# One pipeline of 72 slots instead of a loop over groups and a loop over pairs

## The diff under test

The two loops become one of 75 steps over a sequence of 72 slots: groups 0 to 3, then the pairs, with groups 4 to 7 after pairs 25, 33, 41 and 49. Everything that was indexed by unit is now indexed by slot. C of the late groups is projected into the bank that also holds the gated transposes; a third projection bank is used for the first seven slots. The dt product is one fp32 product of the unsplit operands, and dt comes from eight operations on VectorE, ahead of its first convolution, with a tanh in place of the reciprocal. x comes in one load. The loads of the cumulative rows stand at slot 2 and at slot 7.

```diff
+TOK_LAG, LOAD_LAG, FIRST = 3, 6, 4
+def sequence():
+    units = list(range(FIRST))
+    for j in range(PAIRS):
+        units.append(G + j)
+        if j % PPG == 1 and FIRST <= j // PPG + 1 < G:
+            units.append(j // PPG + 1)
+    return units
+STEPS = UNITS + TOK_LAG
...
     def ps_proj_of(t):
+        return (ps_proj[0], ps_proj[1], ps_off)[t % 3] if t < FIRST + TOK_LAG else ps_proj[t % 2]
+    def ps_c_of(gi):
+        return (ps_misc, ps_out)[gi % 2] if gi < FIRST else ps_misc
...
# sync (loads)
-        for k in range(KD):
-            sp.dma_start(xs[:, k, :], xT[:, k, :]).then_inc(ld_x[k], 16)
+        sp.dma_start(xs[:, :, :], xT).then_inc(ld_x, 16)
...
-        for m in range(RAW, G - 1):
-            load_w(m)
-        sp.wait_ge(scan_done, NCH)
-        sp.dma_start(cum_dram, cumT[:, OWN:S]).then_inc(st_cum, 16)
-        sp.wait_ge(st_cum, 16)
-        sp.wait_ge(x_lo_done, KD)
-        load_cum(0)
-        sp.wait_ge(ln_done, 1)
-        sp.wait_ge(ratio_done, 1)
-        sp.wait_ge(pos_done, 1)
-        load_cum(1)
-        for m in range(G - 1, G + RAW + 1):
-            load_w(m)
...
         for i in range(STEPS):
+            if i == 2:
+                sp.wait_ge(scan_done, NCH)
+                sp.dma_start(cum_dram, cumT[:, OWN:S]).then_inc(st_cum, 16)
+                sp.wait_ge(st_cum, 16)
+                sp.wait_ge(x_lo_done, KD)
+                load_cum(0)
+            if i + RAW + 1 < UNITS:
+                load_w(i + RAW + 1)
...
+            if i == slot(0) + TOK_LAG:
...
+                load_cum(1)
...
# scalar
-            act.wait_ge(ld_x[k], 16)
...
         split_hi(0)
+        split_hi(1)
...
         nc.scalar.activation(u_exp, ab, ACT.Exp, scale=-1.0).then_inc(u_done, 1)
+        nc.scalar.activation(tanh_t, ab, ACT.Tanh, scale=0.5).then_inc(tanh_done, 1)
         nc.scalar.activation(a_exp, dtp[:, 1:2], ACT.Exp).then_inc(a_exp_done, 1)
-        split_hi(1)
         act.wait_ge(w_done, 1)
         nc.scalar.activation(lnw, w1p, ACT.Ln).then_inc(ln_done, 1)
...
# vector, ahead of the loop
-        nc.vector.reciprocal(u_exp, w1p).then_inc(inv_done, 1)
-        dve.wait_ge(inv_done, 1)
-        nc.vector.tensor_tensor(corr, corr, u_exp, ALU.mult).then_inc(ratio_done, 1)
-        nc.vector.tensor_scalar(pos, z, 0.0, None, ALU.max).then_inc(pos_done, 1)
-        conv_taps(0)
-        c_taps(0)
+        dve.wait_ge(tanh_done, 1)
+        nc.vector.scalar_tensor_tensor(out=corr, in0=tanh_t, scalar=1.0, in1=corr, op0=ALU.add,
+                                       op1=ALU.mult).then_inc(share_done, 1)
...
+        dve.wait_ge(ln_done, 1)
+        nc.vector.scalar_tensor_tensor(out=lnw, in0=corr, scalar=-0.5, in1=lnw, op0=ALU.mult, op1=ALU.add).then_inc(l1p_done, 1)
...
+            nc.vector.tensor_tensor_scan(cumT[:, ch], one_row[:, ch], adt[:, ch], 0.0, ALU.mult, ALU.add).then_inc(scan_done, 1)
...
# gpsimd
-        for m in range(G + 2):
-            split_lo(m)
-            if m == 1:
...
-                nc.gpsimd.tensor_tensor(lnw, lnw, corr, ALU.subtract).then_inc(l1p_done, 1)
...
+            if i + 2 < UNITS:
+                split_lo(i + 2)
+            if i == FIRST - 1:
+                for k in range(HPG // 4):
+                    first_diffs(k)
...
# tensor
         def project_c(gi):
+            if quads_before(t, GT_LAG):
+                pe.wait_ge(gT_done, quads_before(t, GT_LAG))
...
         def transpose_gated(part):
+            if part < QUADS:
+                pe.wait_ge(cconv_done, sum(SLOT[gi] < slot(QP * part + QP - 1) + GT_LAG for gi in range(G)))
...
-        pe.wait_ge(wdt_lo_done, 1)
+        pe.wait_ge(ld_wdt, 16)
+        pe.wait_ge(ld_x, 16)
         for k in range(KD):
-            pe.wait_ge(x_lo_done, k + 1)
-            last = mm3(nc, ps_diag[:, :], blk(wdt_hi, 0, k), blk(wdt_lo, 0, k), x_hi[:, k, :], x_lo[:, k, :],
-                       k == 0, k == KD - 1)
+            last = nc.tensor.matmul(ps_dt[:, :], wdt_raw[:, k * P:(k + 1) * P], xs[:, k, :], start=k == 0, stop=k == KD - 1)
...
+        for i in range(STEPS):
+            j, gi = pair_of(i, TOK_LAG), group_of(i, TOK_LAG)
+            if j is not None:
+                to_tokens(j)
+            if gi is not None and gi >= FIRST:
+                c_dot_b(gi)
+            if i < UNITS:
+                project(i)
+                if SEQ[i] < G:
+                    project_c(SEQ[i])
+                else:
+                    gate_slice(SEQ[i] - G)
```

More of the change, by code:

```diff
@@ L47, with slot @@
 RAW, SPLIT, WO, CONV = 3, 3, 6, 4
-TOK_LAG, OUT_LAG = 3, 10
-STEPS = PAIRS + TOK_LAG
-EARLY, MIDDLE, BURST = 16, 24, 4
[L51 to L55, removed]
+TOK_LAG, LOAD_LAG, FIRST = 3, 6, 4
[6 more added lines that the diff above has]
+    return units
+SEQ = sequence()
+SLOT = {m: t for t, m in enumerate(SEQ)}
+def slot(j):
+    return SLOT[G + j]
+STEPS = UNITS + TOK_LAG
+EARLY, MIDDLE, BURST = 16, 24, 4
+EXP_SLOTS = [FIRST] + [slot(PPG * gi - 1) for gi in range(1, G)]
+F_SLOTS = [i for i in range(FIRST + 1, UNITS) if i + 2 not in EXP_SLOTS][:3 * FU]
+SUM_STEP = F_SLOTS[-1] + 3
 FORM_FIRST = SUM_STEP + 3
+UNITS_AT = 38
 def mm3(nc, dst, st_hi, st_lo, mv_hi, mv_lo, first, last):
@@ L132, in build_all @@
     z, ab, u_exp, w1p = (scores_flat[1][:, i * S:(i + 1) * S] for i in range(4))
-    lnw, corr, pos, dtT = (x_tok2[:, i * S:(i + 1) * S] for i in range(4))
+    lnw, corr, tanh_t, dtT = (x_tok2[:, i * S:(i + 1) * S] for i in range(4))
     adt, cumT, dec, wT = (x_tok2[:, i * S:(i + 1) * S] for i in range(4, 8))
@@ L190, in norm_w, with tap_params @@
         return par[:, j, TAPS + 1:TAPS + 2]
-    def tap_params(m):
+    def tap_params(t):
+        m = SEQ[t]
         return bcp[:, m, 0, :] if m < G else par[:, m - G, 0:TAPS + 1]
@@ L213, in wo_raw_at, with group_of, pair_of, out_step @@
         return wo_raw[j % WO][:, :] if j < LAST else w_raw3[:, (j - LAST) * HID:(j - LAST + 1) * HID]
[L216 to L219, removed]
-    def out_at(i):
[L223 to L228, removed]
+    Y_LAG = TOK_LAG + 1
+    SQ_LAG = GT_LAG = Y_LAG + 1
+    EVICT_LAG = GT_LAG + 1
+    MS_LAG = SQ_LAG + 1
+    RS_LAG = MS_LAG + 1
+    ADD_LAG = GT_LAG + 2 + QP
+    HALF_STEP = slot(PAIRS - QP // 2) + TOK_LAG
+    def group_of(i, lag):
+        return SEQ[i - lag] if 0 <= i - lag < UNITS and SEQ[i - lag] < G else None
+    def pair_of(i, lag):
+        return SEQ[i - lag] - G if 0 <= i - lag < UNITS and SEQ[i - lag] >= G else None
+    def out_step(j):
+        return slot(j // QP * QP + QP - 1) + GT_LAG + 2 + j % QP
+    LAST_OUT = max(j for j in range(PAIRS) if out_step(j) < UNITS) + 1
+    def out_at(i):
+        if i < UNITS:
+            return [j for j in range(LAST_OUT) if out_step(j) == i]
+        return {UNITS: [LAST_OUT, LAST_OUT + 1], STEPS - 1: [PAIRS - PPG + 1]}.get(i, [])
+    def loads_at(i):
+        if i < UNITS:
+            return [j for j in (pair_of(i, LOAD_LAG),) if j is not None]
+        return [j for j in (LAST_LOAD + 2 * (i - UNITS), LAST_LOAD + 2 * (i - UNITS) + 1) if j < PAIRS]
+    LAST_LOAD = PAIRS - LOAD_LAG
+    def ps_proj_of(t):
+        return (ps_proj[0], ps_proj[1], ps_off)[t % 3] if t < FIRST + TOK_LAG else ps_proj[t % 2]
+    def ps_c_of(gi):
+        return (ps_misc, ps_out)[gi % 2] if gi < FIRST else ps_misc
     def part_of(j):
@@ L249, in f_unit, with quad_at, group_at, scores_at @@
     def f_unit(i):
-        return F_STEPS.index(i) if i in F_STEPS else None
+        return F_SLOTS.index(i) if i in F_SLOTS else None
     done_tiles = [FN * (n + 1) // P for n in range(FC)]
     tiles = [(done_tiles[n - 1] if n else 0, done_tiles[n]) for n in range(FC)]
[L255 to L270, removed]
+    def quad_at(i, lag):
+        return next((q for q in range(QUADS) if slot(QP * q + QP - 1) + lag == i), None)
+    def group_at(i, lag):
+        return next((gi for gi in range(G) if slot(PPG * gi + PPG - 1) + lag == i), None)
+    def scores_at(i, lag):
+        gi = group_at(i, lag)
+        return gi + 1 if gi is not None and gi + 1 < G else None
+    def quads_before(i, lag):
+        return sum(slot(QP * q + QP - 1) + lag < i for q in range(QUADS))
     block = ctx.enter_context(nc.Block())
@@ L275, in _, with load_w @@
     def _(sp):
[L276 to L279, removed]
+        def load_w(t):
+            if t >= RAW:
+                sp.wait_ge(w_lo_done, t - RAW + 1)
+            sp.dma_start(w_raw[t % RAW], w_tiles[SEQ[t]]).then_inc(ld_w[t % RAW], 16)
         def load_wo(j):
@@ L337, in _ @@
                 load_f(f_unit(i))
[L338 to L342, removed]
+            if i == slot(0) + TOK_LAG:
+                sp.wait_ge(ln_done, 1)
+                sp.wait_ge(lost_done, 1)
+                sp.wait_ge(tanh_done, 1)
+                sp.wait_ge(sp_done, 1)
+                load_cum(1)
+            gi = group_at(i, TOK_LAG + 1)
+            if gi is not None and gi + 2 < G:
+                load_cum(gi + 2)
```

(149 more changed lines are left out.)

207 lines of the change are left out of this document (72 added, 135 removed).

## The program it belongs to

```python
proj = einsum('bsd,ed->bse', x, in_proj_w)        # gate | hBC | dt;  b 2, s 512, d 512
hBC = silu(conv4(hBC) + conv_b)                   # hs: 128 heads x 64;  B, C: 8 groups x 128 each
dt = clip(softplus(dt + dt_bias), 0, 100)         # one value per token and head
A_cum = cumsum(dt * -exp(A_log)) within chunks of 128
Y = (C . B) * exp(differences of A_cum) @ (hs * dt)   # over the own and all earlier chunks
g = (Y + hs * D) * silu(gate)
out = (g * rsqrt(mean of g*g over a group + EPS)) * norm_w @ out_proj_w.T
x = layernorm(x + out)
W = mean_w + mean(|w - mean_w|) * sign(w - mean_w)    # for w1, w3, w2
x = layernorm(x + (silu(x @ W1.T) * (x @ W3.T)) @ W2.T)
```

## Where the time went without the edit

| | before |
|---|---|
| median of three runs | 511.43 us |
| profiled execution, its time | 515.84 us |
| span of that execution (core 4, the slowest) | 514.1 us |
| spans of the eight cores | 500.3 to 514.1 us |
| TensorE busy | 475.7 us, 93% |
| VectorE busy | 352.9 us, 69% |
| ScalarE busy | 319.4 us, 62% |
| GpSimd busy | 304.3 us, 59% |

### Profiler output for the unedited kernel

How to read it: one execution, slowest core, us unless ns; L and a number is a source line. 1 busy time by engine, 2 the same in 40 slices (tenths; PEclk the granted TensorE clock), 3 DMA queues, 4 the chain that set the end, 5 groups by cost and what they waited for, 6 DMA issues and landing times.

```text
span 514.1 us, 6924 instructions; the slowest of 8 cores (500.3 to 514.1 us)
## 1 busy us (share of the span) xinstructions
PE 475.7 (93%) x2433; PEld 370.4 (72%) x2433; DVE 352.9 (69%) x539; ACT 319.4 (62%) x551; POOL 304.3 (59%) x178
## 2 busy tenths in 40 slices
PE   1889779999999999999999899979999999987995
PEld 1678668888778888788888688768887887753542
DVE  2588479786676678676765776477676856868841
ACT  3766587968696696769656865686788743220110
POOL 1474578598749768774959294919795854201000
PEclk9999899999999999999999999989999999998999
DMA  7526585447927975795599649964984441649000
GB/s 185 185 83 177 162 314 160 150 136 220 318 95 209 299 260 170 214 267 185 164 271 304 229 142 275 313 237 141 287 301 173 159 142 59 192 129 341 26 0 20
DMA packets 35890, 98.87 MB, mean 192 GB/s; under 512 B 3728, under 2 KB 10256, under 8 KB 34832
## 3 DMA queue, kind: packets, MB, share of 16 engines
q1 hardware_dynamic: 35856, 98.43, 61.6%
HBM read 98.08 MB, written 0.33 MB: 191 GB/s over the span
## 4 chain that ended last, share of the span: by engine, by line
PE 43%; issue 15%; DMA 14%; DVE 11%; POOL 8%; ACT 8%; SPq 0%; POOLq 0%; ACTq 0%; DVEq 0%
PE bank L61 9%; PE bank L63 9%; PE bank L62 8%; DMA attn<-cum_rows 8%; PE bank L970 6%; PE bank L943 4%; POOL w_lo L777 4%; DVE attn L544 4%; DVE conv L519 3%; DMA f_raw<-in_w_ffn 3%; PE bank L909 3%; PE bank L947 3%; DMA attn<-in_xT 2%; POOL f_raw L782 2%; POOL g L794 1%
## 5 line engine op out<-in xcount | busy, mean ns | idle before, releaser
L777 POOL TENSOR_TENSOR w_lo<-w_raw,w_hi 128x1024 fp32r<-128x1024 f32 x72 | 178.9, 2486 | 91.4 <-ACT w_hi L362 91.3
L519 DVE SCALAR_TENSOR_TENSOR conv<-bank,par,conv 128x511 f32<-128x511 f32 (+2 forms) x192 | 143.2, 746 | 18.0 <-ACT conv L367 13.4
L61 PE MATMUL bank<-x_hi,w_hi 128*128 128x512 f32 (+1 forms) x324 | 131.7, 407 | 22.0 <-DVE x_lo L633 10.7
L63 PE MATMUL bank<-x_hi,w_lo 128*128 128x512 f32 (+1 forms) x324 | 125.9, 389 | 0.0
L62 PE MATMUL bank<-x_lo,w_hi 128*128 128x512 f32 (+1 forms) x324 | 125.7, 388 | 0.0
L61 PEld LDWEIGHTS bank<-x_hi,w_hi 128*128 128x128 f32 x324 | 62.4, 193 | 35.8 <-issue 13.1
L782 POOL TENSOR_TENSOR f_raw<-f_raw 128x448 f32<-128x448 f32 x48 | 67.8, 1413 | 23.6 <-DMA f_raw<-in_w_ffn 23.5
L362 ACT ACTIVATE w_hi<-w_raw 128x1024 fp32r<-128x1024 f32 x72 | 75.6, 1050 | 7.9 <-DMA w_raw<-in_w_tiles 7.9
L367 ACT ACTIVATE conv<-bank,par 128x512 f32<-128x512 f32 x64 | 49.3, 771 | 45.0 <-PE bank L63 44.9
L943 PEld LDWEIGHTS bank<-x_tok,attn 128*128 128x128 f32 x384 | 52.5, 191 | 33.6 <-issue 25.2
L559 DVE TENSOR_TENSOR x_tok<-bank,w_tab 128x512 f32<-128x512 f32 x64 | 43.9, 686 | 44.9 <-PE bank L909 44.8
(11 more groups left out here) (126 smaller groups left out, 631.0 us busy)
## 6 DMA issues: line engine op xcount, KB each, us to landing
w_raw<-in_w_tiles SPq DMA_DIRECT2D x72, 512.0 KB, 5.2
f_raw<-in_w_ffn SPq DMA_DIRECT2D x48, 448.0 KB, 5.1
wo_raw<-in_w_out SPq DMA_DIRECT2D x58, 256.0 KB, 5.7
attn<-cum_rows SPq DMA_DIRECT2D x8, 1024.0 KB, 8.4
w_early<-in_w_ffn SPq DMA_DIRECT2D x4, 896.0 KB, 9.8
attn<-in_w_ffn SPq DMA_DIRECT2D x4, 896.0 KB, 14.1
w_middle<-in_w_ffn SPq DMA_DIRECT2D x2, 896.0 KB, 5.8
x_tok<-in_w_ffn SPq DMA_DIRECT2D x2, 896.0 KB, 8.2
```

Of the source, the lines that this page charges most:

```text
L61: nc.tensor.matmul(dst, st_hi, mv_hi, start=first, stop=False)
L63: return nc.tensor.matmul(dst, st_lo, mv_hi, start=False, stop=last)
L519: return nc.vector.scalar_tensor_tensor(out=acc, in0=src[:, lo - d:lo - d + n], scalar=scale, in1=acc, op0=ALU.mult, op1=ALU.add)
L777: nc.gpsimd.tensor_tensor(w_lo[m % SPLIT][:, :], w_raw[m % RAW], w_hi[m % SPLIT][:, :].bitcast(F32), ALU.subtract).then_inc(w_lo_done, 1)
```

## On the chip

The kernel now needs 1.5% more time.

The kernel after takes 519.39 us (median of four executions, 518.89 to 519.92) against 511.59 us before (510.44 to 513.13, four executions). The ratio is 1.0152, with a 95% interval of 1.0116 to 1.0187: 7.8 us slower, where 5 us faster was forecast.

The account below looks back on a forecast made before the run. TensorE was taken as the bound, except while waiting on other engines. 9.2 us of waits removed and 1 gained, less 3 of new waits at the start and 2 in the loop: about 5 us, 511.4 to 506.5, range 499 to 512.

Parts of the forecast that it names:

- TensorE bounds the loop: Loop: TensorE is busy all 80.00 us from 160 to 240 us, so only its waits can be removed.
- four groups at 5.0 us are moved and not saved: Start to loop: the other four groups still cost 4 x 5.0 us in the loop, about 20 us moved.
- the start gains 1 us: Start: the fp32 dt product runs while x is split, worth about 1 us.
- 9.2 us of waits go: Start, first projection to first pair: 9.2 us of TensorE waits removed, about 5.5 of them at the tile of group 7.
- 3 us of new ones come at the start: Before pair 0: VectorE's groups, clamp, score product and three more convolutions hold TensorE for some 3 us.
- the first convolution comes 0 to 4 us later: Start, VectorE: with the whole dt chain ahead and ScalarE gaining a tanh, its first convolution starts 0 to 4 us later.
- the loop loses 2 us: Loop: 2 us of new waits, where the C bank is shared with the gated transposes.
- the tail is unchanged: Tail: its time stays the same, since TensorE sets it.
- The way to the other side: Start and loop: switches delay dt by 4 us, each inserted group stalls 2.5 us; time 515; slower had chance 0.13.

## Afterwards

### Why the prediction was wrong

The kernel got 7.8 us slower (519.39 us against 511.59, ratio 1.0152), where 5 us faster was forecast, outside the range of 499 to 512. (The terms of the forecast add up to 5.2 us and not to 5, which is of no weight.)

The main cause is the forming of the feed-forward weights in the last slots of the loop. Its first slot is counted from the slot of the distances' sum and its last from the end of the loop, and the longer loop set them nine slots apart instead of four: VectorE forms 18 units there instead of 8, beside the last score product, and where GpSimd splits weight tiles at the same time two units take 5.2 us instead of 1.3. From 400 to 440 us VectorE is busy 37.8 us (28.8 before) and TensorE 36.0 (39.3 before), and the gaps between the transposes of pairs 55 to 58 grow from 5.8 to 6.4 us each to between 6.8 and 8.6. With the forming begun five slots later, and nothing else changed, the mean of the cores whose mean granted clock stayed above 0.975 fell from 514.2 to 506.4 us, against 503.9 before: 7.8 of the 10.3 us by that measure. Two limits belong to this number. The traces put the loss from pair 53 to 63 at 5.1 us, and the edit gives back 6.2 there, a little more than was lost. And the slowest core gained only 4.0 us (519.39 to 515.35), since in each execution of that kernel some cores had a lower clock, in the profiled one 0.81 over 43 us of the tail; why is open.

The second cause is the dt chain at the start, now on VectorE but for ScalarE's functions, and ahead of its first convolution. GpSimd's splits ran beside it, and two of its steps took 2.8 and 2.5 us instead of 0.7 and 0.4. With GpSimd held until the last cumulative sum was done, on top of the later forming, the mean fell by another 2.4 us to 504.0, and the ratio to before was 1.0018 (0.9983 to 1.0054).

Point by point:

- That TensorE bounds the loop, and that four groups at 5.0 us are moved and not saved, was right: a group costs 5.1 us in the loop, and with all eight groups ahead of the pairs and the later forming the mean was 506.7 us against 506.4 with four.
- That the start gains 1 us was right: 0.8 us (15.8 to 14.9 until the first projection, means of eight cores). The 12 small products are replaced by one fp32 product that takes 5.80 us, but while x is split.
- That 9.2 us of waits go and 3 us of new ones come at the start: this step failed. From the first projection to the transposes of pair 1 the kernel before took 66.9 us and after 51.3, 15.7 less, though 20.5 us of groups had left: 4.8 us lost instead of 6.2 won. The wait of some 5.5 us for the weight tile queued behind the cumulative rows did vanish. Two others came. The one at the transposes of pair 0, 4.2 us, is what the 3 us stood for; the one at the third C product, 5.4 us, behind the dt chain, stood in no term. After each the granted clock was 0.50 (1.2 GHz; a matmul at 0.63 us instead of 0.39) while TensorE worked for 5 to 6 us, which costs an estimated 2.6 to 2.9 us each; this stood in no term either. With eight groups first and the later forming the way from the first projection to pair 0 took 66.0 us, against 62.0 before: the new start is longer also with the same groups in it. With GpSimd held and the later forming 2.2 us are still lost on the way to pair 1; what sets the wait of pair 0, then 4.6 us, stays open.
- That the first convolution comes 0 to 4 us later was too little: 5.0 us on the slowest cores, 5.7 in the mean of eight. The price was seen in ScalarE's functions and in the chain standing ahead of it; that VectorE's steps would wait for GpSimd was not. With GpSimd held 4.6 of the 5.7 us were gone.
- That the loop loses 2 us, where the C bank is shared: this is the term that missed the main cause. The sharing of the bank costs nothing that shows, the groups have their 5.1 us. The term should have held the forming, 5.1 us from pair 53 to 63, which the prediction never mentions; its slots could be worked out from the two kernels. Against it stands a gain that was not foreseen either: the stretch from pair 24 to 53 is 2.4 us shorter than before plus the groups' 20.5. Before it took 172.4 us on three cores and up to 180.2 on the slowest, where ScalarE waited 7.9 us for weight tiles; on the slowest core after those waits are 0.6 us, and all eight cores take the same 193.3. With eight groups first all eight take 172.4, so it comes with the one pipeline in either order of the groups.
- That the tail is unchanged held within 0.8 us from pair 63 to the end. The ten units formed earlier bring nothing there.
- The way to the other side that was named, ScalarE's function switches and 2.5 us of stall for each inserted group, had the sign and neither cause. VectorE waited 0.75 us for the logarithm on the slowest core, and the groups bring no stall that shows.

### What to carry to other kernels

When a loop changes its length, list everything whose place is counted from either end of it, also where the diff shows no line of it: here a constant that was left alone more than doubled the side work in the last slots. Work taken off one engine and put on another is priced with what the other engines do at that moment: here a VectorE step of 0.4 us took 2.5 beside a GpSimd operation of 2.4. And a move of work off the start gains only if the start's own chain gets shorter too; otherwise waits come back at the start, as the 5.4 us one here, and the moved work is paid in full.

### What the runs showed of the hardware

- VectorE and GpSimd held each other up in these traces, and only with some operands. A unit of forming took 0.67 us alone and up to 2.82 beside a split of 2.4 us; a scalar product 0.48 and 2.68; four cumulative sums together 1.37 and 3.44. On the other side two splits took 4.72 us alone and 5.56 beside the dt chain. Convolutions beside the same splits kept their 0.75 us; they read one operand from the PSUM banks. The Trainium skill has this in "SBUF — State Buffer", section "SBUF: two separate sides": the two engines share a pair of ports as an exclusive lock, taken by GpSimd or by a VectorE operation with two SBUF inputs (against a GpSimd operation that reads SBUF, as the splits do) or in a two-port mode, and the other blocks to the end of the operation. The rows agree. Reordering VectorE, or holding GpSimd too briefly, only moved the collision to the next steps; holding it to the end of the chain removed it.
- A wait of TensorE was paid twice. After 5.4 and 4.2 us of waiting the same matmul took 0.63 us instead of 0.39 for 5 to 6 us.
- Pairs of cores (0 and 1, 2 and 3, and so on) kept a granted clock of 0.81 for long stretches in some executions: with the first convolution moved ahead of dt's last steps, core 6 had 0.81 in every window from 70 to 200 us, with TensorE busy all the time. Cores with a mean clock of 0.93 or less came in every execution of the two kernels with that edit. Cores at 0.97, with 0.81 over some 43 us of the tail where it was profiled, came in all four executions with the later forming alone, in five of the ten with GpSimd held as well, and in none of the four of after. With the later forming and eight groups first three executions of four had cores below 0.975, one of them with four at 0.86 to 0.91. The kernel before had cores below 0.975 in two of its 20, one of them 567.34 us with four cores at 0.82 to 0.87. Why is open; it was not tried.
